# Where the scan's input is split into high and low parts, and who does its last product

**Profile.** One profiled execution on the slowest core, in us unless ns is written; L12 is line 12 of the kernel. 1 busy time (PEld: TensorE's weight loads), 2 busy tenths in 40 slices (PEclk: granted clock), 3 DMA queues, 4 the chain that ended last, 5 costly groups with the idle time before them and its releaser, 6 DMA issues.

```text
span 180.9 us, 3015 instructions; the slowest of 8 cores (178.8 to 180.9 us)
## 1 busy us (share of the span) xinstructions
PE 141.6 (78%) x773; PEld 109.3 (60%) x773; DVE 116.1 (64%) x221; ACT 89.0 (49%) x243; POOL 90.8 (50%) x98
## 2 busy tenths in 40 slices
PE   0099875993699528999999967898498978999850
PEld 0099774991688316966766844532178934788740
DVE  0009648768999999589999940249998363355442
ACT  2016644749699717794774600022457735133701
POOL 7904059722379939999999997202447100000000
PEclk9999999699699985899999997899999999999998
DMA  4799999997100200000000000089999900000001
GB/s 111 216 311 355 270 308 321 303 326 166 44 0 0 58 2 4 2 0 0 4 0 0 2 0 0 0 281 257 308 309 362 369 11 0 0 0 4 0 0 58
DMA packets 6752, 21.53 MB, mean 119 GB/s; under 512 B 3248, under 2 KB 3504, under 8 KB 5840
## 3 DMA queue, kind: packets, MB, share of 16 engines
q1 hardware_dynamic: 5152, 10.23, 19.9%
q0 software_dynamic: 864, 11.01, 18.5%
q10 hardware_dynamic: 720, 0.09, 0.3%
HBM read 21.07 MB, written 0.26 MB: 118 GB/s over the span
## 4 chain that ended last, share of the span: by engine, by line
PE 56%; DVE 18%; issue 10%; ACT 6%; DMA 4%; POOL 3%; DVEq 1%; SPq 0%; ACTq 0%; POOLq 0%
PE bank L1241 7%; PE bank L1024 7%; PE bank L1001 6%; DMA win<-in_w_in 4%; PE bank L941 4%; PE bank L1033 4%; PE bank L1091 4%; PE bank L1195 4%; DVE state L728 3%; PE bank L1262 3%; PE bank L1223 2%; PE bank L1173 2%; PE bank L1181 2%; PE bank L961 2%; DVE xs L651 2%
## 5 line engine op out<-in xcount | busy, mean ns | idle before, releaser
L367 POOL TENSOR_TENSOR prod<-state,c_all 128x512 f32<-128x512 f32 x32 | 41.1, 1301 | 11.9 <-DVE state L728 11.9
L496 ACT ACTIVATE decay<-dt,neg_a 128x126 f32<-128x126 f32 x128 | 39.0, 389 | 5.2 <-DVE state L728 4.5
L728 DVE TENSOR_TENSOR_SCAN state<-decay,bank 128x512 f32<-128x512 f32 x32 | 37.9, 1207 | 4.3 <-PE bank L1001 3.0
L1001 PE MATMUL bank<-diag_hi,du_t 128*128 128x512 f32 x32 | 17.0, 530 | 11.2 <-DVE state L728 10.4
L1024 PEld LDWEIGHTS bank<-prod,ident 128*128 128x128 f32 x152 | 20.5, 209 | 5.1 <-issue 4.6
L1024 PE MATMUL bank<-prod,ident 128*128 128x128 f32 x152 | 21.5, 292 | 2.5 <-POOL prod L374 2.5
L374 POOL TENSOR_TENSOR prod<-prod 128x512 f32<-128x512 f32 x13 | 17.3, 1333 | 1.9
L941 PE MATMUL bank<-xt,win 128*128 128x128 f32 x64 | 9.3, 310 | 8.8 <-DMA win<-in_w_in 8.8
L651 DVE SCALAR_TENSOR_TENSOR xs<-bank,cw,xs 128x126 f32<-128x126 f32 (+2 forms) x24 | 6.8, 342 | 14.1 <-ACT xs L439 13.7
L1001 PEld LDWEIGHTS bank<-diag_hi,du_t 128*128 128x128 f32 x32 | 6.2, 195 | 15.8 <-issue 15.6
L941 PEld LDWEIGHTS bank<-xt,win 128*128 128x128 f32 x64 | 8.8, 223 | 8.8 <-issue 8.8
(11 more groups left out here) (166 smaller groups left out, 298.0 us busy)
## 6 DMA issues: line engine op xcount, KB each, us to landing
win<-in_w_in SPq DMA_DIRECT2D x8, 512.0 KB, 10.9
gw<-in_gate_w POOLq DMA_DIRECT2D x2, 1792.0 KB, 17.0
uw<-in_up_w POOLq DMA_DIRECT2D x2, 1792.0 KB, 14.7
dw<-in_down_w POOLq DMA_DIRECT2D x2, 1792.0 KB, 20.5
wout<-in_w_out SPq DMA_DIRECT2D x1, 2048.0 KB, 14.9
gs_bc<-in_gate_s SPq DMA_DIRECT2D x1, 896.0 KB, 15.1
c<-in_ctx SPq DMA_DIRECT2D x4, 128.0 KB, 2.8
xt<-in_x_t SPq DMA_DIRECT2D x1, 256.0 KB, 3.0
```

Of the source, the lines that this page charges most:

```text
L367: pool.tensor_tensor(prod[:, q % PRING, :, b * L:(b + 1) * L], state[:, u % SRING, :, :], c_all[:, h * GH:(h + 1) * GH, b * L:(b + 1) * L] ...
L496: ins = act.activation(decay[:, q % DRING, :, n, 1:L], dt[:, d, :].rearrange("p (b l) -> p b l", b=BC)[:, :, 1:L], ACT.Exp, scale=neg_a[:, ...
L728: dve.tensor_tensor_scan(state[:, u % SRING, :, :].rearrange("p n l -> p (n l)"), decay[:, q % DRING, b, :, :].rearrange("p n l -> p (n l) ...
L1001: mm = pe.matmul(to[:, :], du_t[:, pair_slot(p), d % 2, b, :], diag[:, b, h * GH:(h + 1) * GH, :].rearrange("p n l -> p (n l)"), start=(di ...
```

**Starting point.**

| what | us |
|---|---|
| time, median of 3 runs | 183.66 (182.78 to 183.78) |
| time of the profiled execution | 182.44 |
| its span on the slowest core | 180.9 |
| busy: TensorE / VectorE / ScalarE / GpSimd | 141.6 / 116.1 / 89.0 / 90.8 |
| GpSimd busy in the stretch 68 to 76 / 76 to 84 / 84 to 92 / 92 to 100 us | 7.71 / 7.71 / 7.35 / 7.63 of 8.00 |
| TensorE busy in the same stretches | 7.48 / 8.00 / 8.00 / 7.86 of 8.00 |
| VectorE busy from 50 to 60 us | 9.94 of 10.00 |
| eight matmul instructions of L1024, at 100.27 us in the chain, granted clock 1.00 | 0.89 |
| granted clock of TensorE, 108 to 112 / 112 to 116 us | 0.86 / 0.71 |
| end of the last scan / of the last products / start of the last y | 106.44 / 111.97 / 115.35 |

**Task.**

```python
# sublayer 1: selective state space layer, per sequence; D_IN = 1024 channels, N = 16 states
proj = hidden_states @ W_in.T; x, gate = proj[..., :D_IN], proj[..., D_IN:]
x = silu(causal_conv4(x) + conv_b)
ts, Bm, Cm = split(x @ W_x.T); each one rms-normalised
dt = softplus(ts @ W_dt.T + b_dt)
state = state * exp(dt * A) + (dt * x)[..., None] * B[:, None, :]   # a scan over 64 steps
y = einsum('bdn,bn->bd', state, C) + x * D
out = (y * silu(gate)) @ W_out.T
x = layernorm(x + out)
# sublayer 2: linear attention to ctx, 8 heads of 64
qh = softmax(Wq q, axis=channels of a head) * 64 ** -0.5
kh = softmax(Wk ctx, axis=positions)
context = einsum('bhdn,bhen->bhde', kh, vh)
out = Wo @ einsum('bhde,bhdn->bhen', context, qh) + bo; then an l2 norm over channels
x = layernorm(x + out)
# sublayer 3: gated feed-forward, 512 -> 1792 -> 512
```

**Patch.** VectorE no longer splits dt*x before the turn. TensorE turns the unsplit product by plain matmuls with 64 stationary columns each, once into rows 0 to 63 and once into rows 64 to 127, which is twice as many matmuls, each in full precision. ScalarE's copy rounds both halves to the high part, and a new VectorE instruction (`du_low`) overwrites the lower 64 rows with what the rounding left out. Dt, softplus, multiplication and turn are each one unit earlier. The very last product of the 32 moves from GpSimd to VectorE, behind its last scan, in two parts (4 states each); duos 13 and 14 are summed without being halved, as duo 15 was already. The `mt` matrices of the second sequence are scaled by ScalarE, four instructions per tile of two heads, where VectorE used two; the factor 64 ** -0.5 moves into a constant of `ucat`. (Declarations of semaphores are left out below.)

```diff
--- before.py
+++ after.py
@@ -35,7 +35,7 @@
 TILES = KC * BC
 DRING, SRING, PRING, QRING = 3, 4, 4, 4
 LAG, GATED_LAG, OUT_LAG, OUT_FIRST = 3, 2, 3, 20
-HALVED = range(2, DUOS - 1)
+HALVED = range(2, DUOS - 3)
 GATED = 4
 WARM = 5
 LN_EPS, RMS_EPS = 1e-5, 1e-6
@@ -57,8 +57,8 @@
     "pe": [("key", 0, 2), ("key", 1, 2), ("key", 2, 4), ("key", 3, 4), ("pos", 0, 7), ("pos", 1, 7), ("pos", 2, 9),
            ("pos", 3, 9), ("ctx", 0, 11), ("ctx", 1, 11), ("ctx", 2, 12), ("ctx", 3, 12), ("mat", 0, 14), ("mat", 1, 14)]}
 
-PREP = {"pe": {"dt": (-10, 0), "turn": (-5, 4)}, "act": {"soft": (-9, 1), "turn": (-5, 4)},
-        "dve": {"soft": (-9, 1), "du": (-7, 2)}}
+PREP = {"pe": {"dt": (-11, 0), "turn": (-6, 3)}, "act": {"soft": (-10, 1), "turn": (-6, 3)},
+        "dve": {"soft": (-10, 1), "du": (-8, 2), "low": (-5, 3)}}
 DT_PARTS = [(0, 1), (1, 1)] + [(2 * p, 2) for p in range(1, PAIRS)]
 DT_CHUNKS = [first for first, _ in DT_PARTS] + [DC]
 
@@ -145,7 +145,7 @@
         xt, xs, sg, y = lb("xt", [P, KC, P]), lb("xs", [P, DC, P]), lb("sg", [P, DC, P]), lb("y", [P, DC, P])
         dt = lb("dt", [P, DC, P])
         log1 = lb("log1", [P, 2, 2, P])
-        du, du_hl = lb("du", [P, 2, P]), lb("du_hl", [P, 2, BC, 2, L])
+        du = lb("du", [P, 2, P])
         du_t = lb("du_t", [P, 2, 2, BC, P], F32R)
         wx, wdt = lb("wx", [P, DC, 64]), lb("wdt", [P, DI])
         ssm_out, sq, rms = lb("ssm_out", [P, 64]), lb("sq", [P, 64]), lb("rms", [P, 3])
...
@@ -325,7 +326,7 @@
             pool.wait_ge(const_step, 3)
             pool.memset(blocks[64:P, 64:P], 1.0).then_inc(const_step, 1)
             pool.wait_ge(const_step, 4)
-            pool.memset(ucat[64:65, :, P:P + 1], 1.0).then_inc(const_done, 1)
+            pool.memset(ucat[64:65, :, P:P + 1], DH ** 0.5).then_inc(const_done, 1)
             pool.wait_ge(const_done, 1)
             need(pool, "dsk")
             pool.tensor_tensor(diag_d[:, :, :], ident[:, :].unsqueeze(1).to_broadcast([P, DC, P]),
@@ -387,7 +388,7 @@
                 for name, j, c in key_work("pool", s):
                     if name == "pos" and c == 0:
                         key_maxima(j)
-                if s >= 1:
+                if 1 <= s < UNITS:
                     products(s - 1)
                     if s % BC == 0 and s // BC - 1 in HALVED:
                         halve(s // BC - 1)
@@ -481,7 +482,7 @@
                     act.wait_ge(drive_full, NH * BC * (first - 2))
                 act.activation(du_t[:, pair_slot(first // 2), first % 2:first % 2 + n, :, :],
                                prep_ps[:, 0:n * BC * P].rearrange("p (c b d) -> p c b d", c=n, b=BC),
-                               ACT.Copy).then_inc(du_t_done, 1)
+                               ACT.Copy).then_inc(du_t_hi, 1)
 
             def decays(s):
 
@@ -595,11 +596,24 @@
                 act.wait_ge(norm_log, c + 1)
                 act.activation(rn[:, to], rn[:, to], ACT.Exp, scale=-0.5).then_inc(norm_root, 1)
 
+            def late_mat(c):
+                j = BC - 1
+                held, free = att_filled(act, f"mat{c}.{j}")
+                act.wait_ge(rz_done, 2 * j + c + 1)
+                for k in range(2):
+                    for r in (0, 64):
+                        ins = act.activation(mt[j][r:r + 64, 2 * c + k, 64 * j:64 * j + 64],
+                                             held[r:r + 64, k * (P + 1) + r:k * (P + 1) + r + 64], ACT.Copy,
+                                             scale=rz[r:r + 64, 2 * c + k:2 * c + k + 1])
+                ins.then_inc(free, 1)
+
             for t in range(TILES + 7):
                 if 4 <= t < TILES + 4:
                     queries_by_channel(t - 4)
                 if t < TILES:
                     exp_queries(t)
+                if 1 <= t <= 2:
+                    late_mat(t - 1)
                 if 6 <= t < TILES + 6 and t % BC == 0:
                     attention_out((t - 6) // BC)
                 if t >= 9 and t % BC == 1:
@@ -693,15 +707,17 @@
                                                    op0=ALU.add, op1=ALU.max)
                 ins.then_inc(dt_done, 1)
                 dve.wait_ge(dt_done, e + 1)
-                dve.tensor_tensor(du[:, 0:n, :], dt[:, some, :], xs[:, some, :], ALU.mult).then_inc(du_done, 1)
-                dve.wait_ge(du_done, e + 1)
                 if e > 0:
                     dve.wait_ge(du_t_full, e)
-                by_row = du[:, 0:n, :].rearrange("p c (b l) -> p c b l", b=BC)
-                dve.tensor_copy(du_hl[:, 0:n, :, 0, :].bitcast(F32R), by_row).then_inc(du_hi, 1)
-                dve.wait_ge(du_hi, e + 1)
-                dve.tensor_tensor(du_hl[:, 0:n, :, 1, :], by_row, du_hl[:, 0:n, :, 0, :],
-                                  ALU.subtract).then_inc(du_lo, 1)
+                dve.tensor_tensor(du[:, 0:n, :], dt[:, some, :], xs[:, some, :], ALU.mult).then_inc(du_done, 1)
+
+            def du_low(e):
+
+                first, n = DT_PARTS[e]
+                dve.wait_ge(du_t_hi, e + 1)
+                held = du_t[64:P, pair_slot(first // 2), first % 2:first % 2 + n, :, :]
+                dve.tensor_tensor(held, prep_ps[64:P, 0:n * BC * P].rearrange("p (c b d) -> p c b d", c=n, b=BC),
+                                  held.bitcast(F32), ALU.subtract).then_inc(du_t_done, 1)
 
             def copy_c(g):
                 dve.wait_ge(cbc_full, g + 1)
@@ -729,6 +745,16 @@
                     state[:, u % SRING, :, :].rearrange("p n l -> p (n l)"),
                     decay[:, q % DRING, b, :, :].rearrange("p n l -> p (n l)"),
                     drive_ps[u % len(drive_ps)][:, :], 0.0, ALU.mult, ALU.add).then_inc(scan_done, 1)
+
+            def last_products():
+
+                u, b = UNITS - 1, BC - 1
+                dve.wait_ge(scan_done, UNITS)
+                dve.wait_ge(prod_used, DUOS - PRING)
+                for some in (slice(0, GN), slice(GN, GH)):
+                    dve.tensor_tensor(prod[:, (DUOS - 1) % PRING, some, b * L:(b + 1) * L], state[:, u % SRING, some, :],
+                                      c_all[:, (NH - 1) * GH + some.start:(NH - 1) * GH + some.stop, b * L:(b + 1) * L],
+                                      ALU.mult).then_inc(last_prod, 1)
 
             def gated_sum(d):
                 dve.wait_ge(prod_used, NH * (d + 1))
@@ -760,13 +786,13 @@
                     held, free = att_filled(dve, f"mat{c}.{j}")
                     two = held[:, 0:2 * (P + 1)].rearrange("p (c x) -> p c x", c=2)
                     dve.reciprocal(rz[:, 2 * c:2 * c + 2], two[:, :, P:P + 1].squeeze(2)).then_inc(rz_done, 1)
-                    dve.wait_ge(rz_done, 2 * j + c + 1)
-                    for r in (0, 64):
-                        ins = dve.scalar_tensor_tensor(
-                            out=mt[j][r:r + 64, 2 * c:2 * c + 2, 64 * j:64 * j + 64], in0=two[r:r + 64, :, r:r + 64],
-                            scalar=DH ** -0.5, in1=rz[r:r + 64, 2 * c:2 * c + 2].unsqueeze(2).to_broadcast([64, 2, 64]),
-                            op0=ALU.mult, op1=ALU.mult)
-                    ins.then_inc(free, 1)
+                    if j == 0:
+                        dve.wait_ge(rz_done, c + 1)
+                        for r in (0, 64):
+                            ins = dve.tensor_tensor(
+                                mt[j][r:r + 64, 2 * c:2 * c + 2, 64 * j:64 * j + 64], two[r:r + 64, :, r:r + 64],
+                                rz[r:r + 64, 2 * c:2 * c + 2].unsqueeze(2).to_broadcast([64, 2, 64]), ALU.mult)
+                        ins.then_inc(free, 1)
 
             dve.wait_ge(b_full, 1)
             both = bank[4][:, 64:64 + BC * NS].rearrange("p (b n) -> p b n", b=BC)
@@ -778,16 +804,20 @@
             dt_bounded(1)
             dt_times_x(0)
             copy_c(0)
+            du_low(0)
             copy_c(1)
             scan(0)
             dt_times_x(1)
             scan(1)
             copy_c(2)
             copy_c(3)
+            du_low(1)
             gate_bound(0)
             for s in range(UNITS + LAG + GATED_LAG):
                 if 2 <= s < UNITS:
                     scan(s)
+                if s == UNITS - 1:
+                    last_products()
                 if s == GATED - 1:
                     gate_silu(0)
                     gate_bound(1)
@@ -798,6 +828,8 @@
                         dt_bounded(p)
                     if name == "du":
                         dt_times_x(p)
+                    if name == "low":
+                        du_low(p)
                 for name, j, c in key_work("dve", s):
                     keys(name, j, c)
                 done = s - LAG - GATED_LAG + 1
@@ -975,11 +1007,12 @@
             def du_by_token(e):
                 if e >= 1:
                     pe.wait_ge(du_t_done, e)
-                pe.wait_ge(du_lo, e + 1)
+                pe.wait_ge(du_done, e + 1)
                 for c in range(DT_PARTS[e][1]):
                     for b in range(BC):
```

(15 more changed lines are left out.)

**Forecast.** VectorE was taken as the limit up to 68 us, GpSimd from 68 to 112 us with TensorE second, and VectorE in the query tiles; gains 2.8 + 1.1 + 0.1 = 4.0 us gave 179.7 us, within 177.9 to 181.9.

**After the run.** Faster: a run takes 3.8% less time than it did.

The changed kernel takes 176.59 us (median of 4, 175.91 to 176.68) where the kernel before takes 183.54 us beside it: ratio 0.962, interval 0.958 to 0.966, 6.9 us less. The profiled execution's span is 174.4 us on its slowest core against 180.9.

A forecast was written before the change was run, and what follows sets the result against it.

The forecast's parts named there:

- The tail of the scan: Behind the last scan: GpSimd done 3.8 us earlier without two halvings and the last product, TensorE ending near 112.4; gain 2.8 us.
- The clock stayed up there: TensorE's last sums: the lowered clock should not come back, since its waits for GpSimd go; 0.11 us per instruction.
- The scan itself: Scan parts: cast and subtraction of 0.84 + 1.05 us replaced by one 64-row subtraction; net gain 0.1 to 0.3 us.
- the first part's chain: Start of the scan: waits for turn, copy and low part before the first drive, costing about 0.4 us.
- what the later parts before 68 us save: Later scan parts, where VectorE is the limit: losing cast and subtraction for one subtraction helps about 0.7 us.
- The mt matrices: In front of the VectorE-bound query tiles: four scalings, 1.2 us, leave VectorE for ScalarE, which has room; gain about 1.1 us.
- The way to the other side: VectorE waits at new low parts, longer turns delay drives, about 1.3 us at each of four parts: 184.9 us; slower 0.05.

**Why the prediction was wrong.**

I forecast 179.7 us, within 177.9 to 181.9, and faster. It is faster, but the time is 176.6 us, 1.3 us under the range: the forecast gain was 4.0 us, the measured one 6.9 us. The main cause of the 6.9 us is that the split of dt*x into high and low part no longer holds up VectorE ahead of the turn: with this part alone, and its earlier units, the kernel took 180.4 us, 3.1 us less. The last product and the two halvings taken off GpSimd brought 2.7 us alone, the `mt` scalings moved to ScalarE 1.9 us alone. The three add up to 7.7 us, 0.8 us more than the whole change gives. One overlap shows in the profiles: the split alone also shortens the way from the last scan to the last y, from 10.07 to about 9.1 us on five cores, since TensorE's clock no longer falls there, and the tail saves that fall as well. The forecast's error is almost all in the first of them.

**The tail of the scan: right.** I forecast 2.8 us from taking the last product and two halvings off GpSimd. From the last scan to the last y it is 7.30 us where it was 10.13 us on the slowest core, and with the tail changed alone the kernel took 180.9 us, 2.7 us less. The clock stayed up there, as forecast: 1.00 granted from 104 to 116 us, with the sums at 1.95 us per duo.

**The scan itself: the step that failed.** I forecast a net 0.1 to 0.3 us from moving the split of dt*x behind the turn; it brought 3.1 us. Two things in my sum were off, and a run shows what counts in their place.

- I took the first part's chain to be 0.4 us longer, for the low part must now wait for turn and copy. It is 1.0 us shorter: the first scan begins 5.4 us after VectorE's first instruction of dt, before 6.4 us. The cast and the subtraction ahead of the first turn took 0.88 and 0.96 us, beside GpSimd building its diagonals, and the low part takes 0.43 us. VectorE makes the first copy of C meanwhile. I had used only the mean rows of the later parts.
- I priced what the later parts before 68 us save at about 0.7 us in all. No row gives that figure: by the mean times that I used (a cast of 0.84 and a subtraction of 1.05 us off, 0.9 us on) two parts save 2.0 us. And I did not ask what stands behind VectorE there. In the kernel before, the fourth part's cast (1.11 us) and subtraction (1.43 us) hold the scan and the key maxima behind them, and GpSimd waits 3.08 us for the maxima before it can build `kdiag`, a tile that the keys of the second sublayer need. After the change it waits 0.17 us. GpSimd works almost without a gap from there to the end of the scan, so what moves that point moves the end: from `kdiag` to the last y the kernels with the old tail take 47.3 to 49.3 us and those with the new one 45.4 to 46.1 us. It lies 36.9 us after the first instruction of dt, where it was 39.5 us, or 41.1 us on the slowest core.
- Putting cast and subtraction back on VectorE in the changed kernel, where no other engine waits for them, gave 181.8 us, 5.2 us more. Up to `kdiag` it costs 3.9 us, and 5.5 us on three cores on which TensorE's clock fell as well. So it is VectorE's time in its fixed order that costs, not the length of the chain through TensorE.

The earlier units that came with the split matter as well, but only beside it. With nothing but the units moved the kernel took 182.5 and 183.3 us beside 182.3 us, no gain. With the whole change except the units it took 177.65 us on a chip where the kernel before takes 182.3 us, 4.7 us less instead of 6.9, and like cores were 1.8 to 2.0 us slower than in the change. There VectorE stands still for 2.19 us in front of the third low part, until ScalarE has copied the turn, and GpSimd waits 3.98 us for the scan behind it; one unit earlier that wait is gone. With the split in place, one unit sooner only moves GpSimd's wait of 3.0 us to another scan.

Of the 4.26 us on the slowest core, 1.6 us is no work at all. On three of eight cores of the kernel before, TensorE's granted clock fell to 0.50 between 31 and 36 us (16 matmul instructions in 3.4 to 3.6 us, 1.95 us on the other cores), behind 1.48 and 0.73 us in which it waited for the subtraction and the copy of the first part. The other cores have the same two waits without the fall. No core showed this fall in the profiles of the change, of the split alone and of the change without the earlier units; in the five kernels with cast and subtraction on VectorE one to six cores did. That the shorter waits prevent it is what these profiles suggest; no run isolates it. My sum had no such term.

**The mt matrices: right ahead of the query tiles, then given back.** I forecast 1.1 us. The first query subtraction follows 7.30 us on the last y, before 8.54 us: 1.24 us. With this move alone the kernel took 181.6 us, 1.9 us less, of which its profile accounts for 1.1 us. In the whole change the eight subtractions then last 14.33 instead of 13.05 us on the slowest core, since the clock falls in the query tiles on six of eight cores; on the two others they last 13.2 us. The busy times of two cores of the changed kernel from 120 to 124 us (length, PE, PEld, DVE, ACT and POOL busy, PEclk, DMA share, GB/s), first core 1, then core 4:

```profile
120.00:124.00 4.00, 2.49 (x7) 1.33 (x8) 3.89 (x10) 3.38 (x9) 2.08 (x2) 0.71 0.96 280
```

```profile
120.00:124.00 4.00, 2.58 (x16) 1.80 (x17) 4.00 (x10) 3.42 (x9) 2.31 (x3) 1.00 1.05 303
```

The move is not what brings the fall: it is there on six cores with the split alone and on seven with the tail alone, and on two with the mt move alone. With the tail alone, where the clock fell on no core at the end of the scan, it fell on seven in the query tiles, against three in the kernel before. That suggests that a fall which is saved at one place can come back later, but it is not shown: three cores of the kernel before and one of the split alone have both falls, and one core of the tail alone and two of the change have neither.

**The way to the other side.** I had held the strongest way to slower to be VectorE standing still at each low part and longer turns pushing drives back, 184.9 us. Such a wait exists, 2.67 us once at the last part, and costs GpSimd 0.99 us of waiting; from GpSimd's first `kdiag` to the last scan the change is 0.47 us slower. That is a tenth of what the part gained before it. The wait of 2.19 us that comes back when the units are not moved is of the same kind, and about 2 us are lost there, though no run separates the wait from the rest.

**Cast and subtraction cost what GpSimd lets them.** The same pair on the same shapes took 0.73 us where GpSimd was waiting and 1.95 us where it was busy, and 2.54 us in the kernel before at the fourth part; the low part took 0.70 us in either case. The profiles of all eight kernels show one pattern: each of the 80 casts of 128x256 that began while GpSimd was in an instruction ended 0.14 to 0.16 us behind the end of that instruction, and each of the 80 subtractions 0.28 us behind it, while the 96 low parts of 64x512 took 0.69 to 0.70 us, 64 of them beside GpSimd. The Trainium skill, SBUF — State Buffer, section Who interferes with whom, says that a VectorE instruction with two SBUF inputs contends with a GpSimd instruction that reads SBUF, that a copy or cast in a two-port mode contends with GpSimd too and then the one that comes second is fully blocked, while an instruction outside those modes with at most one SBUF input does not contend. The traces agree: the subtraction reads two tiles in SBUF and waits for GpSimd, the low part reads one in SBUF and one in PSUM and does not. In the kernel before, the five casts and five subtractions took 8.0 us of VectorE on the slowest core, and 3.2 us by the times that the same shapes take with GpSimd waiting. How much of the 3.1 us is this contention and how much is the plain work was not separated.

**What to carry to other kernels.**

Price an instruction that you take off an engine by what stands behind it in that engine's order, and by which other engine runs dry meanwhile, not by its mean busy time: here 2.5 us of VectorE ahead of a reduction stood before a wait of GpSimd of 3.1 us, at the point from which it was full to the end. Read the rows of each occurrence, for one line can take 0.30 or 1.11 us. Where VectorE and GpSimd are both busy, let one of VectorE's operands come from PSUM if an engine has to bring the data there anyway. After freeing an engine try again to place the work earlier: the units alone gained nothing, and beside the split they gained about 2 us. And compare kernels that were timed on different chips only through a kernel timed on both.

**What the runs showed of the hardware that I had not expected.**

- TensorE's falls of clock come on some cores and not on others of one execution, with the same program and nearly the same times: 1.6 us at 31 to 36 us, 1.1 to 1.3 us in the query tiles. As the slowest core counts, one such fall is a term of the sum.
- A cast or a two-input subtraction of VectorE that begins inside an instruction of GpSimd ends just behind it (0.14 to 0.16 and 0.28 us), so that it took up to 1.0 us more than with GpSimd waiting. So too in VectorE's last product: its second half took 1.49 us and the first 0.43 us, of equal size; both read two tiles in SBUF, and GpSimd's last product, begun at 102.89 us, between the starts of the two halves, ran until 104.39 us, 0.28 us before the second half ended.
- Turning by plain matmuls in full precision with 64 stationary columns costs about 1.8 times as much as before, not four times, though the instructions are four times as many: for a part of two chunks, 16 instructions took 1.09 us where four had taken 0.60 us at a granted clock of 1.00, and 1.98 us where four had taken 1.06 us at 0.50.
